# A two-layer graph network: silu steps first, two more turned weights kept, softmax rows deferred

## What was changed

1. The order of pass 1 begins with both silu duos (feature tiles 0 and 1, then 2 and 3), and the splines of all four tiles follow. Pass 2 keeps its order.
2. The first slots of the spline pipelines of ACT and DVE are written out by hand (duos 0 to 2, weights 0 to 3), and the pipelines run with other leads: on ACT they are one less than before in the first slots and grow to what they were (`grown`).
3. The weights kept are those of steps 2 and 3 and of steps 12 to 35, instead of 10 to 35; 26 as before. `keep_weight` of step 2, the third turned tile, stands right behind `weight_low(2)`.
4. The raw weights of feature tiles 2 and 3 are loaded 5 steps and 1 step before the end of the aggregation instead of at its end, and the first two weight tiles are turned two steps before that end.
5. Around the softmax, the maxima of rows 0 to 3 are spread before the last block's copy to `stage` is waited for. Other PSUM banks are used, and the maxima of the last two row blocks, two of the three copies out of the last turned block, the second and third part of the softmax rows and two of the `x_low_part` go into the 30-step pipeline. Two tiles (`t_b`, `covered`) move to another place in SBUF.
6. `SHARED_AHEAD` goes from 6 to 12.

The moved declarations of tiles and banks are cut from the diff, and so is the place where `turn_weight` stood before.

```diff
 NB = 16
-SHARED_FROM, SHARED_EVERY, SHARED_AHEAD = 15, 4, 6
+SHARED_FROM, SHARED_EVERY, SHARED_AHEAD = 15, 4, 12
 CB = 42
...
 IT_ORDER = (0, 1, 2, 3, 1, 2, 3, 0)
-DUO_ORDER = ([(0, SILU)] + [(it, k) for it in (0, 1) for k in range(PAIRS)] +
-             [(2, SILU)] + [(it, k) for it in (2, 3) for k in range(PAIRS)] +
+DUO_ORDER = ([(0, SILU), (2, SILU)] + [(it, k) for it in range(FT) for k in range(PAIRS)] +
              [(2, SILU)] + [(it, k) for it in (1, 2, 3) for k in range(PAIRS)] +
...
-FIRST_KEPT = 2 + NS
-KEPT = STEPS - FIRST_KEPT
+KEPT_STEPS = (2, 3) + tuple(range(4 + NS, STEPS))
+KEPT = len(KEPT_STEPS)
 TURNED = tuple(range(STEPS)) + tuple(range(STEPS + KEPT, 2 * STEPS))
...
+def grown(slot_of_growth, lead):
+    return lambda slot: lead + (slot >= slot_of_growth)
 def pipeline(steps, *parts):
-    for slot in range(-max(lead for lead, _ in parts), steps):
-        for lead, part in parts:
-            if 0 <= slot + lead < steps:
-                part(slot + lead)
+    leads = [lead if callable(lead) else (lambda slot, lead=lead: lead) for lead, _ in parts]
+    done = [0] * len(parts)
+    for slot in range(-max(lead(0) for lead in leads), steps):
+        for n, (_, part) in enumerate(parts):
+            while done[n] < min(steps, slot + leads[n](slot) + 1):
+                part(done[n])
+                done[n] += 1
 def gnn_kernel(nc, x, src, dst, W0, a0, base_w, spline_w, W1, b1, W2, b2, gamma, beta, out):
...
         DEN_BANKS = (4, 5, 4)
-        LAST_BANKS = (0, 1, 2)
+        LAST_BANKS = (6, 7, 5)
+        LARGEST_BANKS = (0, 1, 6)
+        LATE_LARGEST = 4
         PASS_BANKS = ((0, 1, 2, 3, 4), (7, 0, 1, 2, 3))
...
             load_raw(1)
-            sp.wait_ge(p_used, CH * J)
+            sp.wait_ge(p_used, CH * J - 5)
             load_raw(2)
+            sp.wait_ge(p_used, CH * J - 1)
             load_raw(3)
...
             copy_stage(act, 1).then_inc(last_staged, 1)
-            copy_counts(act, J - 1, 1)
             def take_largest(r):
                 lo, hi = ROUNDS[r]
                 act.wait_ge(side_ready, side("z_row", r) + 1)
-                act.activation(zm_b[:, lo * P:hi * P], ps[0:P, side_bank("z_row", r), 0:(hi - lo) * P], ACT.Copy)\
+                act.activation(zm_b[:, lo * P:hi * P], ps[0:P, LARGEST_BANKS[r], 0:(hi - lo) * P], ACT.Copy)\
                    .then_inc(zm_row, 1)
...
             take_largest(0)
+            copy_counts(act, J - 1, 1).then_inc(last_copied, 1)
             take_last(0)
-            take_last(1)
             take_largest(1)
-            take_last(2)
-            take_largest(2)
             def high_part(q):
...
                 if j == 0:
-                    act.wait_ge(row_ready, len(ROUNDS) if c else 1)
+                    act.wait_ge(row_ready, c + 1)
                     act.wait_ge(slopes, 1)
...
                     x_high_part(q)
-            pipeline(CH * J, (0, take_chunk), (1, high_part), (2, x_high_late), (3, exponentials))
+            def late_takes(q):
+                if q in (0, 1):
+                    take_last(q + 1)
+                if q == LATE_LARGEST:
+                    take_largest(2)
+            pipeline(CH * J, (0, take_chunk), (1, high_part), (2, x_high_late), (3, exponentials), (3, late_takes))
             def centre(d):
...
             take_sums(CH - 1, range(2, FT))
+            weight_high(1)
+            centre(2)
+            distance(2)
+            square(1)
+            basis_high(1)
+            weight_high(2)
+            clip(2)
+            square(2)
+            weight_high(3)
             def between_duos(d):
...
                         x1_high_part(j)
-            pipeline(2 * DUOS, (0, lambda d: weight_high(2 * d + 1)), (1, skip_first(basis_high)), (4, distance),
-                     (3, skip_first(square)), (0, lambda d: weight_high(2 * d + 2) if 2 * d + 2 < Q else None),
-                     (4, clip), (5, centre), (0, between_duos))
+            pipeline(2 * DUOS, (0, starting_at(2, lambda d: weight_high(2 * d + 1))), (1, starting_at(2, basis_high)),
+                     (grown(7, 3), starting_at(3, distance)), (grown(9, 2), starting_at(3, square)),
+                     (0, starting_at(1, lambda d: weight_high(2 * d + 2) if 2 * d + 2 < Q else None)),
+                     (grown(8, 3), starting_at(3, clip)), (grown(6, 4), starting_at(3, centre)), (0, between_duos))
             def count_high(q):
...
             largest_z(1)
+            x_low_part(0)
             softmax_rows(0)
-            largest_z(2)
             def merge(q):
...
                     invert(c, j - 1)
-            for j in range(EARLY_X):
-                x_low_part(j)
             pipeline(CH * J, (2, merge), (1, low_part), (2, weigh),
-                     (2, lambda q: softmax_rows((3, 5).index(q) + 1) if q in (3, 5) else None),
+                     (2, lambda q: x_low_part(q + 1) if q + 1 < EARLY_X else None),
+                     (2, lambda q: largest_z(2) if q == 1 else None),
+                     (2, lambda q: softmax_rows((4, 8).index(q) + 1) if q in (4, 8) else None),
                      (1, lambda q: x_low_part(q) if EARLY_X <= q < J else None),
                      (0, denominators), (0, normalise))
             denominator(CH - 1)
-            dve.wait_ge(p_used, CH * J)
-            for t in range(2):
+            def take_last_sum(t):
+                dve.wait_ge(p_used, CH * J)
                 dve.tensor_copy(agg[:, t, chunk(CH - 1)], ps[:, t, 0:W]).then_inc(last_agg_taken, 1)
-            dve.wait_ge(agg_ready, (CH - 1) * FT)
-            position(0)
             def cube(d):
...
             def keep_weight(q):
-                if FIRST_KEPT <= q < STEPS:
+                if q in KEPT_STEPS:
                     dve.tensor_copy(kept_weight(q), turned_weight(q)).then_inc(w_kept, 1)
...
                     position(pair_of(d) // PAIRS)
+            basis_low(0)
+            take_last_sum(0)
             weight_low(0)
-            basis_low(0)
+            take_last_sum(1)
+            dve.wait_ge(agg_ready, (CH - 1) * FT)
+            position(0)
+            weight_low(1)
+            basis_low(1)
+            weight_low(2)
+            keep_weight(2)
+            cube(2)
+            weight_low(3)
+            fold(2)
+            part_pair(2)
+            keep_weight(3)
             def between_steps(q):
...
                         add_x(j)
-            pipeline(2 * DUOS, (0, first_half_added), (0, lambda d: weight_low(2 * d + 1)), (2, cube),
-                     (0, lambda d: keep_weight(2 * d + 1)), (1, skip_first(basis_low)), (2, fold),
-                     (0, lambda d: weight_low(2 * d + 2) if d < 2 * DUOS - 1 else None), (2, part_pair),
-                     (0, lambda d: keep_weight(2 * d + 2)),
+            pipeline(2 * DUOS, (0, first_half_added), (0, starting_at(2, lambda d: weight_low(2 * d + 1))),
+                     (0, starting_at(2, lambda d: keep_weight(2 * d + 1))), (1, starting_at(2, basis_low)),
+                     (2, starting_at(3, cube)), (2, starting_at(3, fold)),
+                     (0, starting_at(1, lambda d: weight_low(2 * d + 2) if d < 2 * DUOS - 1 else None)),
+                     (2, starting_at(3, part_pair)), (0, starting_at(1, lambda d: keep_weight(2 * d + 2))),
                      (0, lambda d: between_steps(2 * d)), (6, next_position),
...
             pe.wait_ge(fast.block_taken, J - 1)
-            pe.wait_ge(last_staged, 1)
             def spread_largest(r):
                 pe.wait_ge(mx_step, 2 * r + 2)
-                pe.wait_ge(*((zm_row, 1) if r == 2 else (side_taken, side("z_row", 0))))
+                if r == 2:
+                    pe.wait_ge(last_taken, 1)
                 for n, j in enumerate(range(*ROUNDS[r])):
-                    last = spread(pe, ps[0:P, side_bank("z_row", r), n * P:(n + 1) * P], mx[:, j:j + 1], P)
+                    last = spread(pe, ps[0:P, LARGEST_BANKS[r], n * P:(n + 1) * P], mx[:, j:j + 1], P)
                 last.then_inc(side_ready, 1)
+            spread_largest(0)
+            pe.wait_ge(last_staged, 1)
+            pe.wait_ge(side_taken, side("z_row", 0))
             turn_round(pe, LAST_BANKS[0], 0).then_inc(last_turned, 1)
-            spread_largest(0)
+            spread_largest(1)
             turn_round(pe, LAST_BANKS[1], 1).then_inc(last_turned, 1)
+            pe.wait_ge(last_copied, 1)
             turn_round(pe, LAST_BANKS[2], 2).then_inc(last_turned, 1)
-            spread_largest(1)
-            spread_largest(2)
+            def turn_weight(q):
+                at_least(pe, w_lo, q - 1)
+                if q < STEPS:
+                    at_least(pe, w_kept, sum(k <= q - 2 for k in KEPT_STEPS))
+                    pe.wait_ge(raw_in[STEP_ORDER[q][0]], 32)
+                else:
+                    pe.wait_ge(w_kept, KEPT)
+                    pe.wait_ge(reload_in, 48)
+                for ot in range(FT):
```

(27 more changed lines are left out.)

## The computation

```python
HW = h @ W
s, t = HW @ a[:512, 0], HW @ a[512:, 0]
e = leaky_relu(s[row] + t[col], 0.2)
m = segment_max(e, row)
ex = exp(e - m[row])
att = ex / segment_sum(ex, row)[row]
agg = segment_sum(att[:, None] * h[col], row)
basis = _b_splines(agg, grid)                 # 8 cubic basis functions of each of 512 features
out0 = silu(agg) @ base_w.T + einsum('nip,oip->no', basis, spline_w)
x1 = layernorm(x + out0)
# layer 1: sum over neighbours + x1, two dense layers with relu, batch norm, + x1; then
out = layernorm(x1 + layer1(x1))
```

## The kernel as it stood

| what | before |
|---|---|
| time, median of 3 runs | 622.0 us (621.99 to 622.56) |
| time of the profiled execution | 621.26 us |
| its span in the profile | 619.5 us |
| PE busy, share of span | 550.9 us, 89% |
| DVE busy | 467.2 us, 75% |
| ACT busy | 424.3 us, 68% |
| counting stage, about | until 108 us |
| softmax and aggregation, about | 108 to 205 us |
| spline layer, about | 205 to 440 us |
| chain that ended last | PE 69%, DVE 16%, ACT 10%, issue 3%, DMA 1% |

### One profiled run, no edit

One profiled execution on the slowest core, in us unless ns is written; L12 is line 12 of the kernel. 1 busy time (PEld: TensorE's weight loads), 2 busy tenths in 40 slices (PEclk: granted clock), 3 DMA queues, 4 the chain that ended last, 5 costly groups with the idle time before them and its releaser, 6 DMA issues.

```text
span 619.5 us, 7966 instructions
## 1 busy us (share of the span) xinstructions
PE 550.9 (89%) x2819; PEld 462.3 (75%) x2819; DVE 467.2 (75%) x995; ACT 424.3 (68%) x652; POOL 7.1 (1%) x27
## 2 busy tenths in 40 slices
PE   5678676699999579999999999999999989999992
PEld 2435453589999468888778867777888889999992
DVE  6999988787877478898999799999789372303166
ACT  2498998567675987778776779997984274425353
POOL 2000000000000000000000000000000020000000
PEclk9988977799999979999999999999999999999997
DMA  8100000610000610000000130000002010000005
GB/s 235 10 2 1 2 0 2 256 50 1 2 0 1 256 51 0 1 0 1 2 0 2 56 115 1 1 0 2 2 0 69 10 59 1 2 0 3 0 1 165
DMA packets 12430, 21.04 MB, mean 34 GB/s; under 512 B 2550, under 2 KB 5792, under 8 KB 12389
## 3 DMA queue, kind: packets, MB, share of 16 engines
q1 hardware_dynamic: 12389, 20.51, 10.4%
HBM read 17.95 MB, written 2.56 MB: 33 GB/s over the span
## 4 chain that ended last, share of the span: by engine, by line
PE 69%; DVE 16%; ACT 10%; issue 3%; DMA 1%; ACTq 0%; SPq 0%; DVEq 0%
PE ps L1700 11%; PE ps L1702 11%; PE ps L1701 11%; PE ps L1660 4%; PE ps L1662 4%; PE ps L1661 4%; PE ps L1735 4%; PE ps L1736 4%; PE ps L1675 3%; PE ps L1748 3%; PE ps L1750 3%; PE ps L1749 3%; DVE weighed L1063 2%; DVE oh_key L1075 2%; ACT pen L427 2%
## 5 line engine op out<-in xcount | busy, mean ns | idle before, releaser
L1700 PE MATMUL ps<-wh,bh 128*125 128x512 f32 x360 | 147.3, 409 | 11.6 <-DVE wl L1273 7.8
L1702 PE MATMUL ps<-wh,bl 128*125 128x512 f32 x360 | 142.5, 396 | 0.0
L1701 PE MATMUL ps<-wl,bh 128*125 128x512 f32 x360 | 142.3, 395 | 0.0
L1700 PEld LDWEIGHTS ps<-wh,bh 128*125 128x125 f32 x360 | 67.2, 187 | 28.5 <-DVE wl L1273 9.9
L1702 PEld LDWEIGHTS ps<-wh,bl 128*125 128x125 f32 x360 | 67.2, 187 | 17.1
L1701 PEld LDWEIGHTS ps<-wl,bh 128*125 128x125 f32 x360 | 67.3, 187 | 14.4
L1550 PE MATMUL ps<-oh_key,oh_src 125*128 125x230 f16 (+24 forms) x315 | 57.0, 301 | 20.5 <-ACT oh_src L695 13.8
L840 ACT ACTIVATE wh<-ps 128x512 fp32r<-128x512 f32 x46 | 27.5, 598 | 50.0 <-PE ps L1702 48.6
L1550 PEld LDWEIGHTS ps<-oh_key,oh_src 125*128 125x128 f16 x315 | 28.4, 113 | 40.4 <-DVE oh_key L1075 31.6
L1283 DVE TENSOR_TENSOR bl<-duo,bh 128x1250 fp32r<-128x1250 f32 x36 | 52.3, 1452 | 0.9 <-ACT bh L848 0.9
L1273 DVE TENSOR_TENSOR wl<-ps,wh 128x512 fp32r<-128x512 f32 x46 | 31.5, 685 | 25.5 <-ACT wh L840 25.3
(11 more groups left out here) (188 smaller groups left out, 1131.4 us busy)
## 6 DMA issues: line engine op xcount, KB each, us to landing
raw<-in_L_gnn_spline_w SPq DMA_DIRECT2D x5, 2048.0 KB, 8.5
x_f<-in_x SPq DMA_DIRECT2D x1, 2240.0 KB
out<-x_f SPq DMA_DIRECT2D x4, 448.0 KB
base<-in_L_gnn_base_w SPq DMA_DIRECT2D x6, 256.0 KB, 8.8
w_st<-in_L_gnn_W SPq DMA_DIRECT2D x1, 1024.0 KB, 6.4
w1f<-in_L_gnn_W SPq DMA_DIRECT2D x1, 1024.0 KB, 5.0
w2f<-in_L_gnn_W SPq DMA_DIRECT2D x1, 1024.0 KB, 5.1
out<-x_f SPq DMA_DIRECT2D x2, 224.0 KB
```

The lines of the kernel that those rows point to most:

```text
L1700: pe.matmul(o, high, wh[q % 2][:, :], start=start, stop=False)
L1701: pe.matmul(o, high, wl[q % 2][:, :], start=False, stop=False)
L1702: last = pe.matmul(o, low, wh[q % 2][:, :], start=False, stop=stop)
```

## Timing with the edit

About level: a run takes 0.37% less time than it did.

The changed kernel took 619.22 us (median of 7 runs, 618.06 to 622.47), the kernel before 621.99 us beside it (621.61 to 622.56): a ratio of 0.9963 with a 95% interval of 0.9945 to 0.9981. That is 2.8 us faster by the medians (1.2 to 3.4 us by the interval). The forecast was 613 us.

A forecast was written before the change was run, and what follows sets the result against it. The prediction took TensorE to bound the kernel and summed 2 (counting) + 2.5 (softmax) + 6 (spline start) - 1.5 (DVE in pass 1) = 9 us gained, giving 613 us, with a range from 608 to 618.5 us.

The forecast's parts named there:

- The counting stage: TensorE waited 13.8 us for ACT's one-hot tiles; making them 12 chunks ahead should save an estimated 2 us, possibly nothing.
- The softmax: Before the aggregation's first product: maxima spread earlier save about 1.8 us, deferred copies and row work another 1 us; counted 2.5 us.
- TensorE's clock from 120 to 126 us: After the aggregation's first product: the clock of 0.52 in this window probably stays.
- The start of the spline layer: Second silu duo gives TensorE nearly 8 us of work during the first spline duo's chain; first step 1.6 us earlier; gain 6 us.
- a stall of 3 us: Before the first spline duo, which still ends late: TensorE stalls some 3 us, within the 6 us gain.
- DVE in pass 1: From 290 to 350 us DVE is nearly full and loses the mid-pass silu duo's rest; an estimated 1.5 us of stalls return.
- way to the other side: DVE limits all of pass 1, gains become stalls, reordered copies hold up the aggregation: about 624 us; chance of slower 0.03.

## Afterwards

### Why the prediction was wrong

The kernel went from 621.99 to 619.22 us (ratio 0.9963, 0.9945 to 0.9981) where I had forecast 613 us, with a range down to 608 and up to 618.5 us. The direction was right. The sum was 10.5 us gained in three places (counting 2, softmax 2.5, start of the spline layer 6) less 1.5 us in pass 1, which is 9 us. It left out the largest loss, and two of its three gains did not come. Below, a step of the spline layer is the work on one weight tile, counted from 0 (pass 1 is steps 0 to 35, pass 2 steps 36 to 71), a duo is two steps that share a basis tile, and a slot is one turn of the software pipeline, in which each engine does one duo's worth of every part.

**Main cause of the outcome.** The new start of the spline layer gains 4 to 6 us, and an exchange of two instructions of DVE gives back 3.9 us in pass 2. The change lists `cube` behind `basis_low` (the low part of the basis, `bl`) in every slot, where it stood ahead of it. ACT's `clip` may write its buffer only when the cube has read it, so ACT fell behind (8.0 us of waits for the cube in the changed kernel), then the weights came late, and steps 36 to 61 took 93.7 us where they took 89.8 us before. With the cube put first again in pass 2 alone, the changed kernel took 615.29 us (ratio 0.9914) and these steps 89.85 us; with the new order put into pass 2 of the kernel before, that one took 625.0 us (ratio 1.0062) and the steps 93.7 us. Both ways round, the swap alone is the 3.9 us of these steps; in time it made 3.9 us one way by the medians of two sessions (3.0 us by the ratios), and 3.7 us the other way.

**The step that failed** was therefore a missing one: I read what moved at the start of the pipelines and took their steady state for unchanged, since the lead of every part ends where it was. The order of the parts within a slot had changed too, and that was in the diff. I had even said that DVE was full in pass 1, busy for 59.06 of 60 us, and should have asked what its order was worth. The Trainium skill, "Trainium Architecture — The Big Picture", section "Inside one NeuronCore", states that each engine has its own instruction stream and that the engines synchronize only through semaphores. The trace agrees: ACT's `clip` waited 8.0 us in nine waits for a cube that in pass 2 had only been moved back on DVE by one instruction of 1.46 us.

**The counting stage, forecast at 2 us: missed.** TensorE had waited 13.8 us for one-hot tiles of ACT, and making them 12 chunks ahead took that wait away. The stage did not get shorter: the last product began at 104.8 us instead of 104.4 us, and the time turned into waits for DVE and for ACT's copies. With 6 ahead in the changed kernel the 13.8 us were back and that product began at 104.45 us. A wait behind which other full engines stand (DVE is busy for 83.0 of the 92 us from 20 to 112 us) is worth nothing by itself. The time with 6 ahead (620.84 us, ratio 0.9994, 0.9977 to 1.001) does not exclude an effect elsewhere, up to the forecast 2 us; no trace shows where it would be.

**The softmax, forecast at 2.5 us: the mechanism held, the gain was lost.** The first product came 1.5 us earlier in the profile (1.7 us from the end of counting, with this part alone). But I took the deferred work for free, because it was off the path ahead of the first product; behind it, DVE does the rows just ahead of the low part of x that TensorE waits for. With the softmax part alone the first product was 1.3 us early, two waits of 1.75 and 0.99 us for that low part followed, the last step of the aggregation started at 202.40 us as before at 202.41, and the kernel took 622.58 us, ratio 1.0019 (1.0008 to 1.003). I had also expected TensorE's clock from 120 to 126 us to stay at 0.52; it was 0.67 in the changed kernel, and 0.74 in the profile of a kernel that is the one before up to there, so it varies without the change.

**The start of the spline layer, forecast at 6 us with a stall of 3 us: right in the length of the stall, wrong in its reason, uneven in the gain.** The stall came out at 2.65 us, four steps in, where I had expected it, but not because the basis of the first spline duo was late. That basis was complete at 223.65 us, while the low weight that step 4 needed was begun at 226.26 us, since DVE had the cube and the fold of the next duo (1.46 and 0.81 us) in front of it. That the two lengths agree is luck. I had also put the 7.5 us of before down to the wrong thing: that wait stood ahead of the second step of the first silu duo, which needs no spline basis, only its weight, and ACT had that weight behind 12 us of centre, distance, clip and square for the duos that follow. In the changed kernel ACT makes it ahead of them, at 208.26 us, so the written-out order removed this wait; what the second silu duo adds to that no run tells apart. Step 0 itself followed the last step of the aggregation 2.2 us sooner, 0.9 us of it by the two turned weights that moved, so 1.3 us where I had forecast 1.6 us.

From step 0 to step 6 the layer took 33.4 us before and 29.4 us after in the profiled execution, but 27.2 us in the version with the cube put first in pass 2, whose first 7 steps are the same program. The difference is TensorE's clock after that stall of 2.65 us: from 227 to 231 us the granted clock was 0.50 in the changed kernel's profile, and it was 1.00 from 215 to 245 us in the other. Products of 512 columns followed each other in 0.43 us in the first and in 0.23 us in the second. My sum put nothing for the clock behind a stall, neither the 2 us that it cost in the kernel before (step 1, behind the 7.5 us, lasted 5.95 us where 3.92 us are usual) nor this. The Trainium skill, "TensorE: Matmul & The Clock Gate", section "Wait — 56ns, not 53.3ns?", gives 426.7 ns cold and about 215.7 ns warm for this width; the trace agrees on the first and shows 0.23 us for the second here, and the measured one stands. So the same stall costs 2.65 us in one execution and about 2.8 us more in another: step 4 alone lasted 6.85 us (227.00 to 233.85) in the changed kernel and 4.02 us (226.54 to 230.56) in the other. That fits the spread of the changed kernel, 618.06 to 622.47 us, and its profiled execution, the slowest, with a mean clock of 0.946 against 0.957 in the profile before. In the changed kernel with only 6 tiles ahead, a profiled execution of 618.58 us had the same stall and 4.03 us for step 4. That this one stall makes the whole spread is argued, not shown.

**DVE in pass 1, forecast at a loss of 1.5 us: right.** From step 6 to step 36 the changed kernel lost 1.4 us against the one before, all of it between steps 16 and 28. That is where the silu duo had stood before (steps 18 and 19), and DVE was busy for 50.3 of the 50.5 us.

**The sum.** With the spline part alone and the cube first in pass 2 the kernel took 616.84 us (ratio 0.9914), the same ratio as with everything else of the change added. So the spline start, less pass 1, is worth about 5 us, the softmax part and the tiles made ahead together are worth nothing that shows, and the swap costs 3.9 us. That adds up to about 1 us, and 2.8 us were measured, with an interval of 1.2 to 3.4 us; the clock behind the stall makes differences of this size between executions. My "way to the other side", in which DVE limits pass 1 so that all is lost, did not occur; the loss sat in pass 2, where the same engine was busy for 84.1 of 89.8 us before.

### What to carry to other kernels

When a software pipeline is rewritten for its first slots, compare the order within a slot of the steady state, too: a part moved back by one instruction of 1.46 us cost 3.9 us over 25 steps, because another engine's buffer hung on it. Where the leads of one engine change in the middle, look whether the order on the other engine should change with them. Here the low part first in both passes took 619.22 us and the cube first in both 624.24 us, while the low part first in pass 1 and the cube first in pass 2 took 615.29 us. From the middle of pass 1, where ACT's square is made a slot earlier, the cube first was no longer slower (55.7 us from step 22 to step 36, against 56.0 us); no run changed the order there alone. And work taken from ahead of a first product has to be placed behind what the next steps wait for, or it only moves the wait.

### What I had not expected of the hardware

Two versions that are the same program up to that place, with the same stall of 2.65 us, came out of it at 0.43 us a product in one execution and at 0.23 us in the other, which is a granted clock of 0.5 (1.2 GHz) or of 1.00 (2.4 GHz), and 2.8 us of time. A third, the spline part alone, went on at 0.23 us, fell to 0.43 us after four products and was back at 0.23 us some 3 us later. After its stall of 7.5 us in the kernel before, TensorE went on at half the clock (0.43 us a product) until about 224 us; behind the short stall both levels were seen. A change that makes a long stall short may so leave a kernel whose time spreads more: 4.4 us from the fastest to the slowest of 7 runs after, against 0.95 us in the 7 runs of before beside them (2.3 us in 19 runs of another session).
